# A graph kernel: ScalarE's gate copy and the last chunk's row sums in another order

**Profiler page.** One profiled execution on the slowest core, in us unless ns is written; L12 is line 12 of the kernel. 1 busy time (PEld: TensorE's weight loads), 2 busy tenths in 40 slices (PEclk: granted clock), 3 DMA queues, 4 the chain that ended last, 5 costly groups with the idle time before them and its releaser, 6 DMA issues.

```text
span 1470.5 us, 33037 instructions
## 1 busy us (share of the span) xinstructions
PE 1085.5 (74%) x5842; PEld 715.4 (49%) x5843; DVE 1055.9 (72%) x2681; ACT 743.2 (51%) x2149; POOL 643.5 (44%) x598
## 2 busy tenths in 40 slices
PE   2897788868777877787778777877778714078895
PEld 2786565634444444444444444444444402078895
DVE  5675888877778777777777777877878782955422
ACT  1443344466666666666676666666676607000001
POOL 5600100056666666666666666666766621000000
PEclk9999999989998998999899899999999957589995
DMA  4555544410100000101010101010111200000000
GB/s 99 149 187 196 168 150 144 140 35 15 17 16 16 16 17 16 27 16 17 15 17 15 17 15 29 16 17 15 17 17 16 18 16 6 16 2 1 0 1 17
DMA packets 78530, 63.46 MB, mean 43 GB/s; under 512 B 47460, under 2 KB 67908, under 8 KB 78378
## 3 DMA queue, kind: packets, MB, share of 16 engines
q1 hardware_dynamic: 56158, 42.62, 10.1%
q0 software_dynamic: 17968, 18.58, 6.9%
q10 hardware_dynamic: 4380, 1.99, 0.6%
HBM read 37.75 MB, written 25.39 MB: 43 GB/s over the span
## 4 chain that ended last, share of the span: by engine, by line
PE 36%; DVE 20%; issue 17%; ACT 11%; ACTq 6%; DVEq 6%; DMA 2%; SPq 1%; POOL 0%; POOLq 0%
PE psum L881 17%; PE psum L907 8%; DVE low L1105 8%; ACT low L710 5%; PE psum L819 5%; ACTq L391 3%; DVE low L1066 3%; PE psum L835 2%; DVE low L1132 2%; DVE low L1103 2%; ACT low L763 2%; DVEq L1066 1%; ACT low L724 1%; DVEq L391 1%; ACTq L710 1%
## 5 line engine op out<-in xcount | busy, mean ns | idle before, releaser
L881 PE MATMUL psum<-low 128*128 128x384 f32 (+1 forms) x1044 | 461.5, 584 | 142.1 <-DVE low L1105 141.8
L569 POOL DMA_INDIRECT low<-hidden_table,low x172 | 214.5, 1247 | 365.1 <-issue 193.0
L1066 DVE TENSOR_SCALAR low<-iota_w,low,win_off 128x350 f16<-128x350 f16 x1120 | 341.4, 372 | 27.3 <-issue 24.3
L881 PEld LDWEIGHTS psum<-low 128*128 128x128 f32 x1044 | 210.9, 216 | 292.1 <-issue 252.5
L710 ACT ACTIVATE low<-iota_w,low 128x128 f16<-128x128 f16 x840 | 263.7, 389 | 120.3 <-issue 120.3
L1105 DVE SCALAR_TENSOR_TENSOR low<-iota_w,low 128x1200 f32<-128x1200 f16 x174 | 255.7, 1470 | 6.3 <-DVE low L1103 0.2
L835 PE MATMUL psum<-low 128*128 128x350 f16 x1120 | 216.7, 325 | 39.0 <-DVE low L1069 31.7
L573 POOL DMA_INDIRECT low<-node_table,low x174 | 208.0, 1195 | 54.8 <-issue 52.1
L570 POOL DMA_INDIRECT low<-emb_table,low x174 | 173.0, 994 | 53.0 <-issue 52.7
L907 PE MATMUL psum<-low,big 128*128 128x144 bf16 x1875 | 123.1, 231 | 71.8 <-DVEq L1211 63.6
L835 PEld LDWEIGHTS psum<-low 128*128 128x128 f16 x1120 | 104.4, 101 | 120.7 <-DVE low L1069 43.7
(11 more groups left out here) (204 smaller groups left out, 941.8 us busy)
## 6 DMA issues: line engine op xcount, KB each, us to landing
hidden_table<-big SPq DMA_DIRECT2D x75, 255.0 KB, 2.5
big<-in_edge_attr_dram SPq DMA_DIRECT2D x75, 195.3 KB, 2.9
low<-emb_table,low POOLq DMA_INDIRECT x174, 2.3
low<-node_table,low POOLq DMA_INDIRECT x174, 3.2
low<-near_lists SPq DMA_DIRECT2D x172, 2.0 KB, 1.6
low<-hidden_table,low POOLq DMA_INDIRECT x172, 2.9
big<-in_edge_attr_dram SPq DMA_DIRECT2D x25, 78.1 KB
hidden_table<-big SPq DMA_DIRECT2D x25, 76.5 KB
```

The source lines that it names most:

```text
L569: gp.indirect_dma_start(rec[u], None, table, bass.IndirectOffsetOnAxis(ap=item[u][:, 0:1].bitcast(I32), axis=0)).then_inc(rec_in[u], 16)
L881: mm = pe.matmul(bk(bank, 0, (hi - lo) * H), hot_m[r], spread[r][:, lo:hi, :].rearrange("p b h -> p (b h)"), start=False, stop=False, skip ...
L1066: hot = v.tensor_scalar(hot_w[u % 2][e], iota_w[:, :WC], code[:, bass.ds(t + e, 1)], cols_of(win_off, w, 1), ALU.subtract, ALU.is_equal)
```

**Old kernel.**

- median of 3 runs: 1471.13 us (1469.26 to 1471.25)
- the profiled execution: 1472.32 us, span 1470.5 us
- busy: PE, DVE, ACT, POOL: 1085.5, 1055.9, 743.2, 643.5 us
- chain that ended last, by engine: PE 36%, DVE 20%, issue 17%, ACT 11%, ACTq 6%, DVEq 6%
- granted TensorE clock, mean: 0.89

**Reference program.**

```python
def layer0(h, src, dst, attr, distances, z, mult, W1, b1, W2, b2, emb, adaptW, gamma, beta):
    gate = silu(attr @ W1.T + b1) @ W2.T + b2
    gate = gate + sum(emb[z[src]] * (emb[z[dst]] @ adaptW.T), -1, keepdims=True)
    cw = where(distances < 6.0, 0.5 * (cos(pi * distances / 6.0) + 1.0), 0.0)
    msg = gate * h[dst] * (cw * mult[dst])[:, None]
    agg = segment_sum(msg, src, N) / clip(segment_sum(mult[dst], src, N), 1e-8)[:, None]
    return layernorm(h + agg, gamma, beta)

def layer1(x, row, col, weight, bias):          # Chebyshev, 4 orders
    ew = (row != col); deg = segment_sum(ew, row, N); dis = where(deg > 0, rsqrt(deg), 0)
    prop = lambda h: segment_sum((-dis[row] * ew * dis[col])[:, None] * h[row], col, N)
    t = [x, prop(x)]; t += [2 * prop(t[1]) - t[0]]; t += [2 * prop(t[2]) - t[1]]
    return sum(t[k] @ weight[k] for k in range(4)) + bias

x = layernorm(x + layer0(x, ...))               # 3125 nodes x 48
x = layernorm(x + layer1(x, src, dst, ...))     # 103125 edges
```

**Patch.** ScalarE copied, at the start of step u, the gate that the step before had summed. Now it copies, in step u, the gate that this same step sums, behind the one-hots of the next window and ahead of the store; one copy ahead of the loops makes up for the shift. In the last turn too the order is transposed rows, one-hots (where there are any), gate, store. The last chunk's degrees stand ahead of the late passes and no longer behind them.

```diff
-            def keep_gate(t, u):
+            def next_gate(t, u):
 
-                act.wait_ge(gate_summed, t * U + u + 1)
-                act.copy(gate[(u - 2) % U], bk(3, 0, H)).then_inc(gate_copied, 1)
+                act.wait_ge(gate_summed, t * U + u + 2)
+                act.copy(gate[(u - 1) % U], bk(3, 0, H)).then_inc(gate_copied, 1)
...
                 for u in range(U):
                     w = EARLY + t * U + u
-                    keep_gate(t, u)
                     turn_rec(t, u)
                     if ahead or u < U - 1:
                         lo_hots(w + 1, u + 1)
+                    next_gate(t, u)
                     store(w, COUNT_BANK[u % 2], before if ahead or u < U - 1 else after)
                 degrees(c, j)
 
+            act.wait_ge(gate_summed, 1)
+            act.copy(gate[U - 2], bk(3, 0, H)).then_inc(gate_copied, 1)
             lo_hots(EARLY, 0)
...
-            with act.Fori(0, n_more) as k:
-                for u in range(U):
-                    keep_gate(PT + k, u)
-                    turn_rec(PT + k, u)
-            keep_gate(n_more + PT, 0)
-            turn_rec(n_more + PT, 0)
-            keep_gate(n_more + PT, 1)
             for b in range(NB):
                 act.wait_ge(deg_made, (QC - 1) * ST * TOTS + 1 + b)
                 act.activation(deg_junk[:, :CHUNK], counts[:, b, (QC - 1) * CHUNK:QC * CHUNK], ACT.Copy, accum_out=deg_parts[:, QC - 1, b:b + 1]).then_inc(deg_made, 1)
+            with act.Fori(0, n_more) as k:
+                for u in range(U):
+                    turn_rec(PT + k, u)
+                    next_gate(PT + k, u)
+            turn_rec(n_more + PT, 0)
+            next_gate(n_more + PT, 0)
             act.wait_ge(deg_made, (QC - 1) * ST * TOTS + 1 + NB)
             act.sem_inc(loop_left, 1)
```

**Forecast.** The loop was taken to be bound by a ring through three engines, 42 turns of some 20.5 us. 1471.1 - 27 (gate waits) - 18.5 (row sums) = 1425.6 us; predicted 1426 us, 1406 to 1437 us in 8 of 10 cases.

**Outcome.** The kernel now needs 3.6% less time.

| | before | after |
|---|---|---|
| median of 4 runs | 1471.19 us (1469.26 to 1474.0) | 1418.02 us (1417.64 to 1419.4) |
| ratio, 95% interval | | 0.9639 (0.9622 to 0.9656) |
| span of the profiled execution | 1470.5 us | 1416.3 us |
| first message (VectorE) | 302.9 us | 302.4 us |
| the 42 turns, from there to the end of the totals | 876.1 us | 851.0 us |

The account below looks back on a forecast made before the run.

Parts of the forecast that it names:

- The row sums: Last chunk, ahead of the late passes: the 25 sums (about 24.5 us) fall where ScalarE waits for VectorE's totals, saving 18.5 us.
- The gate in the turns: In the 42-trip loop, copying the gate earlier cuts VectorE's waits by 0.65 us a turn, 27 us.
- The first step's 0.30 us: First step of each turn: gate copy ahead of store and row sums comes about 2 us sooner, removing the 0.30 us wait.
- The third step's 0.35 us: Third step of each turn: the gate copy, put ahead of the store of the counts, starts 0.35 us sooner.
- an unlikely risk: In the turns, shifted gaps change TensorE's low-clock time: 1485 us, or under 1380 us the other way; either called unlikely.
- The strongest way to the other side: In each turn one more message product at low clock, 3.67 not 2.26 us: 1.4 us 42 times, 1485 us; slower 0.02.

**Why the total was right, though two of its sizes were not.**

The prediction was 1426 us with a range of 1406 to 1437 us, faster; 1418.02 us was measured (ratio 0.9639, 0.9622 to 0.9656), 53 us faster where 45 us were forecast. The main cause is the gate's copy ahead of the store, which shortened the 42 turns by 25.1 us; the row sums moved ahead of the late passes gave 17.9 us; 10.7 us came from TensorE's clock in the last projection. The three and 0.5 us ahead of the turns make up the 54.2 us between the spans. That the total fell inside the range is in part luck: by the estimate below about half of what the turns gave, and all of what the projection gave, came from a clock that the sum had not counted.

**The row sums: right in mechanism and size.** It was said that the 25 sums of ScalarE fit beside VectorE's 25 totals, last no longer than these and take nothing from them, and that 18.5 us go. The stretch from the first late total to the step behind the late passes went from 67.1 to 49.2 us, 17.9 us. With the gate's copy moved alone (1446.7 us in all), VectorE still waited 20.8 us for the sums; with the sums moved alone (1449.1 us), the stretch was 49.0 us. A total took 0.97 us with ScalarE's sums beside it and without.

**The gate in the turns: right in mechanism, near in total (25.1 us for 27 us), wrong in how it is made up.** A turn is one of 42 trips of the loop and has four steps; in each, VectorE multiplies a message by the gate. VectorE waited for ScalarE's copy of the gate, which stood behind ScalarE's copy of the counts (the store) and, in the first step of a turn, behind its row sums as well. It was said that each turn gives 0.35 us in the third step and 0.30 us in the first, 0.65 us in sum. A usual turn went from 20.85 to 20.49 us and, late in the loops, from 20.48 to 20.07 us, about 0.4 us. Two things failed there.

- The first step's 0.30 us was read from one late turn and multiplied by 42. Of the 42 turns of the kernel before, the last 12 have it (0.29 to 0.65 us), the first and the 30th have a longer one, and 28 have none; VectorE's first-step message at 515.85 us, below, is one of these. With the copy put behind the store but ahead of the row sums, which keeps this part alone, the kernel took 1441.0 us and the turns were 3.9 us shorter, not 12.6 us.
- The third step's 0.35 us is there on ScalarE, but not whole in the turn. In the late turn that was read, ScalarE's copy of the transposed rows started 5.95 us behind the first step's message, not 5.73 us, since the low-clock stretch now took in the transpose behind the product as well (0.42 us, not 0.27 us). Of 0.35 us, 0.14 us came through there; in an earlier turn 0.44 us did, 9.79 us from the first to the third step's message where it was 10.23 us. The two messages of that turn, before and after:

```profile
515.85 0.27 DVE L1103 SCALAR_TENSOR_TENSOR low<-low 128x48 f32<-128x48 f32 x1
...
526.08 0.27 DVE L1103 SCALAR_TENSOR_TENSOR low<-low 128x48 f32<-128x48 f32 x1 [3.09 <-ACT low L729]
```

```profile
511.89 0.27 DVE L1104 SCALAR_TENSOR_TENSOR low<-low 128x48 f32<-128x48 f32 x1
...
521.68 0.27 DVE L1104 SCALAR_TENSOR_TENSOR low<-low 128x48 f32<-128x48 f32 x1 [2.65 <-ACT low L729]
```

**What filled the gap was the clock, which the prediction had named only as an unlikely risk.** Before, five turns took 21.9 to 22.2 us, because the low clock there covered a whole message product (4.34 us) and the counting product behind it (1.67 us). After, there is none of these, which is worth 6.4 us (their excess over 20.85 us, added up). And three turns had their first product at the full clock, 2.26 us: two of 18.39 us where 20.07 us were usual, and the last, 16.18 us where it was 18.70 us; that is 3.4 us and some 2.1 us. So of 25.1 us, about 12 us are clock and the rest, about 13 us, are put down to the waits themselves. This split is an estimate from the lengths of the turns and is not shown, as no run holds the clock fixed: TensorE's busy time in the turns fell by 6.6 us only (691.1 to 684.5 us), and in the usual late turn that was read the first product took longer than before (3.78 us, not 3.67 us). That the 25 us as a whole follow from the copy's place is shown by the kernel with the copy moved alone: turns of 849.8 us, with the same short ones and no long ones. With the copy behind the store the turns took 872.2 us, and four were long again.

**The projection: missed.** The prediction counted nothing behind the late passes. The same 150 products took 28.3 us at a mean clock of 0.54 before and 17.6 us at 1.00 after. It is a by-product of when the propagation starts, set against the steps of TensorE's clock, and not of the work that was moved. (The projection is TensorE's last stretch, the propagation the one before it; the clock steps up from low to full just behind the propagation's first product.) In the changed kernel, a pure delay of VectorE by 24 memsets, 23 us, put the projection back to 28.4 us (1450.5 us in all); one memset more gave 17.4 us and 1441.5 us; two memsets alone, 1.9 us, gave 28.2 us and 1431.8 us. In eight traces the projection took 17.4 to 17.6 us where the clock stepped up at most 3.2 us behind the first propagation product, and 28.2 to 28.4 us where it did so at 3.6 us or later. In these the clock fell again 129.7 us behind that step, inside the projection; in the others it had stayed low for 6.8 us and not 3.4 us between the last two orders of the propagation, and then did not fall before the projection's end. Why the clock does so is open. The length of TensorE's idle stretch, the rival, is ruled out as the cause: 69 us of it went with a projection of 17.4 us, 47 us with one of 28.2 us.

The Trainium skill, "TensorE: Matmul & The Clock Gate", Part 1, says that the engine's monitor is "free-running", so that where a kernel's products meet it moves the moment of the step up. The traces agree that the moment moves: the step came between 3.0 and 5.8 us behind the first product, with the same products each time. By that page of the Trainium skill it varies by 500 ns either way; here it spans 2.8 us, and the measurement decides. The same page of the Trainium skill puts the penalty of the ramp below 1% of a typical span; the 10.7 us here are 0.7% of the span, but they are a fifth of what this change gave, and they fall 130 us behind the ramp.

**The strongest way to the other side** was one more message product at the low clock in each turn, 1485 us. It did not happen: low-clock stretches became fewer, and the mean clock went from 0.89 to 0.91.

**What to carry to other kernels.**

Before a wait read in one trip is multiplied by the number of trips, look at several trips and at the distribution of their lengths: here the first-step wait was missing in 28 of 42, and five long trips hid 6 us. Work of one engine that stands behind another's last result is worth moving beside any stretch in which the engine idles; the gain is the time by which it stuck out, and it can be read from two rows. When a change moves the start of a TensorE stretch, compare the granted clock of every later stretch before explaining the total: here a delay of 2 us cost 11 to 14 us, so a difference of 10 us need not come from the edit's own work.

**What was not expected of the hardware.**

- The same kernel, with one memset of 0.96 us more ahead of the norms, is 8 to 9 us faster (1450.5 and 1441.5 us), by the clock of a stretch that starts some 175 us behind that memset.
- In the turns, a product at the low clock is found once in nearly each turn, in its first step, behind two idle times of TensorE, one for ScalarE's copy and one for the message (1.35 us at 832.70 us). The idle time alone does not decide it: after the change, the product at 983.11 us ran at the full clock (2.26 us) behind 1.61 us of waiting, the one at 1100.14 us partly at the low clock (3.78 us) behind 0.99 us.
- One kernel, the one with the row sums moved alone, ran in two groups 5 to 12 us apart (spans of 1442.7 and 1444.9 us, of 1449.9 and 1454.3 us), with mean clocks of 0.902 to 0.904 and 0.894. Only the longest has a trace; that the groups differ in the projection is read from the mean clock and not shown, and the mean clock is a weak sign of it: with 2 memsets the projection took 28.2 us at a mean clock of 0.903.
